# Attention scores: two heads in one matmul with 128 stationary columns, in place of two column halves

**Trace summary.** How to read it: one execution, slowest core, us unless ns; L and a number is a source line. 1 busy time by engine, 2 the same in 40 slices (tenths; PEclk the granted TensorE clock), 3 DMA queues, 4 the chain that set the end, 5 groups by cost and what they waited for, 6 DMA issues and landing times.

```text
span 413.6 us, 9988 instructions
## 1 busy us (share of the span) xinstructions
PE 355.7 (86%) x3665; PEld 289.6 (70%) x3665; DVE 302.2 (73%) x621; ACT 216.3 (52%) x448; POOL 239.7 (58%) x265
## 2 busy tenths in 40 slices
PE   0499687999999999999999967577779999999991
PEld 0345576899989999998999957445456776776760
DVE  3869767567666767666766568789998898888861
ACT  3444556453543546353544375363537687686771
POOL 0499826363535355462535476634448797897891
PEclk9999898999999999999999968868989999999997
DMA  3991000000000000000000000000000000000000
GB/s 91 362 266 28 7 8 8 8 8 4 11 5 10 6 6 6 6 0 0 0 0 0 2 0 2 0 2 0 0 1 1 2 1 25 0 16 9 0 25 25
DMA packets 11835, 9.86 MB, mean 24 GB/s; under 512 B 1401, under 2 KB 10402, under 8 KB 11810
## 3 DMA queue, kind: packets, MB, share of 16 engines
q1 hardware_dynamic: 11810, 9.53, 8.1%
HBM read 8.48 MB, written 1.05 MB: 23 GB/s over the span
## 4 chain that ended last, share of the span: by engine, by line
PE 44%; DVE 24%; POOL 14%; issue 8%; ACT 6%; DMA 1%; SPq 1%; DVEq 0%; POOLq 0%; ACTq 0%
PE psum L1001 6%; PE psum L1002 5%; PE psum L1003 5%; POOL att_a L431 5%; POOL att_a L407 4%; PE psum L1152 4%; PE psum L1174 4%; PE psum L1244 3%; DVE att_a L948 3%; PE psum L1245 3%; PE psum L1246 3%; PE psum L1266 2%; ACT att_a L546 2%; DVE cst L865 2%; PE psum L1032 2%
## 5 line engine op out<-in xcount | busy, mean ns | idle before, releaser
L458 POOL TENSOR_TENSOR parts<-att_b,parts 128x512 fp32r<-128x512 f32 x72 | 92.0, 1291 | 38.1 <-ACT parts L620 30.1
L599 ACT ACTIVATE att_a<-psum 128x512 f32<-128x512 f32 x72 | 42.9, 599 | 35.1 <-PE psum L1003 34.3
L1001 PE MATMUL psum<-parts 128*128 (+2 forms) x160 | 52.4, 328 | 4.2 <-ACT att_d L527 3.1
L961 DVE SCALAR_TENSOR_TENSOR att_b<-psum,att_a 128x512 f32<-128x512 f32 x72 | 49.4, 691 | 4.0 <-ACT att_a L599 0.9
L948 DVE TENSOR_TENSOR att_a<-psum,att_a 128x512 f32<-128x512 f32 x64 | 44.0, 688 | 11.0 <-ACT att_a L599 7.1
L620 ACT ACTIVATE parts<-att_b 128x512 fp32r<-128x512 f32 x72 | 44.9, 625 | 11.1 <-DVE att_b L961 11.1
L1002 PE MATMUL psum<-parts 128*128 (+2 forms) x160 | 49.8, 311 | 0.0
L1003 PE MATMUL psum<-parts 128*128 (+2 forms) x160 | 49.7, 310 | 0.0
L431 POOL TENSOR_TENSOR att_a<-att_a,cst 128x1024 f32<-128x1024 f32 x16 | 30.5, 1904 | 32.0 <-DVE cst L911 32.0
L400 POOL TENSOR_TENSOR lnst<-lnst,eps 128x1 f32<-128x1 f32 x16 | 3.0, 189 | 72.2 <-DVE lnst L886 72.2
L1244 PE MATMUL psum<-parts 128*128 128x512 f32 x72 | 40.1, 556 | 1.5 <-POOL parts L458 0.8
(11 more groups left out here) (203 smaller groups left out, 843.3 us busy)
## 6 DMA issues: line engine op xcount, KB each, us to landing
x_sb<-x SPq DMA_DIRECT2D x4, 256.0 KB, 6.3
ctx<-ctx SPq DMA_DIRECT2D x16, 64.0 KB, 1.8
out<-att_d SPq DMA_DIRECT2D x4, 256.0 KB, 2.3
cst<-consts SPq DMA_DIRECT2D x1, 560.0 KB, 6.6
att_a<-L_xattn_Wq SPq DMA_DIRECT2D x1, 512.0 KB
att_a<-L_xattn_Wkv SPq DMA_DIRECT2D x1, 512.0 KB
att_c<-L_xattn_Wkv SPq DMA_DIRECT2D x1, 512.0 KB, 6.6
bv_b<-L_xattn_bkv SPq DMA_DIRECT2D x1, 512.0 KB, 8.0
```

The costliest lines, as they stand in the source:

```text
L458: tt(in_lo[c % 3], inner_sl[c % IN_SLOTS], f32(in_hi[c % IN_SLOTS]), ALU.subtract).then_inc(pool_inlo, 1)
L599: activation(relu_sl[c % 3], bank(H_BANKS[c % 3]), ACT.Relu).then_inc(act_relu, 1)
L961: stt(inner_sl[c % IN_SLOTS], bank(H_BANKS[c % 3]), 0.0, once, ALU.max, ALU.mult).then_inc(dve_inner, 1)
L1001: mm(out, w[0], v[0], start=True, stop=False)
```

**Old kernel.**

| What | Before |
|---|---|
| Time, median of 3 runs | 415.12 us (414.25 to 415.21) |
| Profiled execution: time, span | 415.41 us, 413.6 us |
| Mean granted TensorE clock | 0.952 |
| PE busy (matmul) | 355.7 us, 86% |
| PEld busy (weight load) | 289.6 us, 70% |
| DVE busy | 302.2 us, 73% |
| POOL busy | 239.7 us, 58% |
| ACT busy | 216.3 us, 52% |
| Score matmuls, L1174: PE | 36.4 us, 1024 records |
| Score matmuls, L1174: PEld | 32.5 us, 1024 records |

**Computes.**

```python
q = (query_sequence @ Wq + bq).reshape(b, tq, H, DQ)      # 32 x 64 x 16 x 64
k = kv[..., :H * DK].reshape(b, tkv, H, DK)
scores = jnp.einsum('bqhd,bkhd->bhqk', q, k) / jnp.sqrt(jnp.float32(DK))
scores = jnp.where(causal[None, None, :, :], scores, neg_inf)
attn = jax.nn.softmax(scores, axis=-1)
out = jnp.einsum('bhqk,bkhd->bqhd', attn, v).reshape(b, tq, H * DV)
```

**Modification.** The two heads `2c` and `2c + 1` of a sequence, which lie side by side in `zq`, are one stationary operand of 128 columns. The result of the two goes to the same 128 partitions and 64 columns as before. A tile has 16 such matmuls in place of 32; the waits and what is released stay as they were.

```diff
-                        for h in range(H):
-                            last = mm(bank(2 + b)[(h % 2) * S:(h % 2 + 1) * S, (h // 2) * S:(h // 2 + 1) * S], zq[:, 2 * (s % 2) + b, h, :],
+                        for c in range(HP):
+                            last = mm(bank(2 + b)[:, c * S:(c + 1) * S], zq[:, 2 * (s % 2) + b, 2 * c:2 * c + 2, :].rearrange("p h q -> p (h q)"),
                                       ctxt[t.slot][:, b * S:(b + 1) * S], start=True, stop=True)
                         last.then_inc(pe_s, 1)
```

**Forecast.** TensorE was taken to bound the kernel where the change acts. The score step's growth of 1.24 us a tile, 19.9 us over 16 tiles, less idle time in the opening window, left 18.9 us: 434 us, range 430 to 437.5.

**Effect.** Run time went up by 3.8%.

The changed kernel takes 430.62 us (median of 4 runs, 429.17 to 432.26) against 415.16 us before (414.25 to 415.49): 15.5 us more, a ratio of 1.0377 with a 95% interval of 1.0335 to 1.0419. The profiled executions have spans of 413.6 us before and 427.3 us after, 13.7 us apart; the later one is the fastest of its four.

What follows compares the result with a forecast made beforehand.

Steps and rivals of the forecast that it cites:

- The load sets the pace: Score matmuls: a record with 128 stationary columns is bound by its weight load, about 111 ns, despite 64 moving columns.
- The cheapness of before came from two halves taking turns: Score step before: 64 records cost 2.31 us, about 36 ns each, because two 64-column halves take turns.
- The new step: Score step of a tile: 32 x 111 ns = 3.55 us, 1.24 us more a tile, 19.9 us over 16 tiles.
- The part that arrives: Whole kernel: 18.9 us of the 19.9 us sum taken as the net delay.
- Nothing else is removed: Work besides the score matmuls: the additions, the maximum and the bytes stay the same.
- one or two early tiles: Opening window, TensorE busy 13.93 us: one or two early tiles hide their part of the growth in idle time.
- The way to the other side: Score matmuls: loads hide behind shorter streams, 56 ns a record, kernel at about 407 us; chance of over 0.3% faster 0.04.

**Why the prediction was right, and where its sum was off.**

The kernel was forecast at 434 us, in a range of 430 to 437.5 us, and took 430.62 us: 3.4 us under the forecast and 0.6 us above the lower end. The cause was right; the sum had two misses that pull opposite ways, and that the time still fell inside the range is in part their luck.

The main cause: each score matmul with 128 stationary columns goes at the pace of its own weight load, about 110 ns a record, while the kernel before had two column halves taking turns at 34 to 36 ns for a record with half the work, pauses included. Two such records did in about 70 ns what one does now in 110 ns. The score step of a tile grew from 2.31 us to 3.61 us, on an engine that was already busy for 16.6 to 16.9 of every 17 us from 77 to 230 us, and the kernel became 15.5 us slower.

- **The load sets the pace: right.** The forecast took 111 ns from a bias product with 128-column loads and only two moving columns. The changed step measures 110 ns. It takes 3.58 us with 32 moving columns, 3.61 us with 64 and 3.67 us with 128, at full clock, so the stream is hidden behind the load. The Trainium skill, in "TensorE: Matmul & The Clock Gate", section "LDWEIGHTS (loading the stationary operand)", says that the time of a load goes by its columns; by its figure 128 columns are estimated at 107 ns, and the traces agree with 110 to 113 ns for a record.

- **The cheapness of before came from two halves taking turns: right, and shown.** With all even heads of a sequence first and then all odd heads, and the same 32 matmuls, the step took 3.34 us and the kernel 427.8 us against 414.08 us. The Trainium skill, in "TensorEngine Tiling (Array Packing)", section "Key Properties", says that different tiles of the array can run loads and matmuls in parallel; the traces agree, with two records in each 58 ns in alternation and one in each 58 ns inside one half.

- **The new step was sized a little low.** It was forecast at 3.55 us and 1.24 us of growth; it measures 3.61 us and, by the same tile, 1.30 us. The other steps from the 3rd tile on grew by 1.30 to 1.34 us and the first two by 1.57 us each, from 2.02 to 3.59 us. The 16 together are 21.7 us, not the 19.9 us of the forecast.

- **The part that arrives was sized too high: the step that missed.** The forecast took 1.0 us off its sum for idle time in the opening tiles and let 18.9 us through; 15.5 us came in the medians, and 13.7 us between the two profiled executions, 8.0 us less than the 21.7 us by which the steps grew. "Nothing else is removed" was wrong in effect, as waits on the same engine went away. The starts of the score steps show where:

| | Before | After | Delay so far |
|---|---|---|---|
| Score step of the 3rd tile | 75.88 us | 76.08 us | 0.20 us |
| Score step of the 16th tile | 224.77 us | 238.30 us | 13.53 us |
| End of the span | 413.6 us | 427.3 us | 13.7 us |

  The growth of the two opening tiles, 3.1 us, was nearly all taken up by idle time and by the clock: the query products behind the second score step took 11.98 us before and 9.14 us after. The forecast had this idea, but only as "one or two early tiles" in idle time. In the kernel before, TensorE was busy for 0.98 us of the 2.60 us up to 70.60 us, and then ran at a granted clock of 0.50 for 2.80 us; in the kernel after it was busy for 2.32 us of the same 2.60 us and stayed at 1.00. These are the two stretches, first in the trace before and then in the trace after (busy us and records of PE, PEld, DVE, ACT, POOL, then granted clock and DMA):

```profile
68.00:70.60 2.60, 0.98 (x6) 0.77 (x6) 1.29 (x3) 1.76 (x4) 2.44 (x3) 0.94 0.00 0
70.60:73.40 2.80, 2.73 (x12) 2.73 (x13) 1.52 (x4) 1.59 (x5) 1.68 (x1) 0.50 0.00 0
...
68.00:70.60 2.60, 2.32 (x20) 2.10 (x19) 2.22 (x4) 1.59 (x6) 2.11 (x3) 1.00 0.00 0
70.60:73.40 2.80, 1.69 (x14) 1.49 (x14) 1.80 (x4) 2.46 (x6) 1.54 (x3) 1.00 0.00 0
```

  From the 3rd to the 16th tile, 13 steps grew by about 1.3 us each, 17.2 us in all, and 13.33 us arrived. Of the other 3.9 us, 2.8 us lie in the products that form the queries for two tiles. Before, five of the six such groups waited once for ScalarE to empty a bank. In the group of the rows below the undisturbed records follow every 0.12 us, and about 0.50 us was lost:

```profile
139.87 0.28 PE L1003 MATMUL psum<-parts 128*128 x1
140.38 0.39 PE L1001 MATMUL psum<-parts 128*128 x1 [0.23 <-ACT att_d L527]
140.61 0.28 PE L1002 MATMUL psum<-parts 128*128 x1
```

  The six groups took 46.1 us before and 43.3 us after, where the records follow without a break. That the longer score step gave ScalarE the time fits the run with the even heads first: with a step of 3.34 us it shows no such wait behind the 3rd tile either. The transposes ahead of the score steps gave back another 1.2 us, at 0.97 us before and 0.87 us after; before, the weight loads paused for 0.17 us ahead of those of the scores, and the trace after lists no such pause there from the 3rd tile on. A TensorE that is 98% busy still had such small waits to give back.

  From the start of the 16th score step to the end, the growth of that step, 1.3 us, shows up as 0.17 us only; where the rest was regained is not settled.

- **The way to the other side did not occur.** The forecast's strongest counter-case was that loads hide behind shorter streams, at 56 ns a record and 407 us. With half of the moving columns a record still took 112 ns at full clock, which is the direct answer.

**What to carry to other kernels.**

Fewer matmuls are not less time: where the moving side is short, count what one load of the stationary columns costs, and whether neighbouring matmuls go to different column halves, so that they run side by side. A matmul in the same kernel with the same stationary shape and almost no moving columns gives the load's price before anything is changed. When a step on the busiest engine grows, look for small waits on that engine that the growth fills; here the growth of 21.7 us in the steps became 13.7 us between the profiled executions and 15.5 us in the medians.

**What the runs showed of the hardware that was not expected.**

With 32 moving columns in place of 64 the changed kernel became slower, 466.36 us against 430.62 us, though its score step took no longer at full clock (3.58 us against 3.61 us). The profile's waits list none for TensorE from 76 to 265 us, and its stretches show it busy for 1.00 of every 1.00 us, yet the granted clock went between 1.00 and 0.50 many times, that is between 2.4 and 1.2 GHz. It fell after a score step in which each 110 ns load had 32 moving columns beside it, and the 0.50 then held from about 84 to 90 us. It did not fall after every such step: from 142.30 to 152.00 us it stayed at 1.00. The mean granted clock of the run was 0.863, against 0.962 with 64 moving columns, where the attention stretches all show 1.00. So a TensorE that the profile shows as busy without a break can still lose half its clock; what brings it about, no run here isolates.

The order of the heads alone, with the same matmuls and both halves in use, made 13.7 us of difference (427.8 us with the even heads first against 414.08 us in alternation): two records share 58 ns when neighbours go to different column halves, and each takes 58 ns when they go to the same one.
